# Embedding products of all pairs in plain fp32 as loaded, in place of products of rounded parts

## The chip, the cores and the metric

The kernel runs on all 8 cores of one Trainium2 chip. Every core executes the same program on inputs whose sequences are ordered differently, and there is no traffic between the cores. The metric is the device time of the slowest core in microseconds, as the median of several runs. PE is the tensor engine, PEld its weight loads, DVE the vector engine, ACT the scalar engine, POOL the GpSimd engine and SP the engine that issues the plain DMAs.

## What is computed

Sixteen sequences of 128 tokens pass through one layer. The part that the change touches is the first line, the adaptive embedding `h`; the rest follows on it.

```python
# tokens x: (16, 128); width 256; 16 heads of 16
out = einsum('nh,dh->nd', head_emb[clip(x)], head_w)          # tokens below 2500, rows of 256
out = where(mask_i, einsum('nh,hd->nd', emb_i[idx], lin_i), out)   # three tails, rows of 64, 64, 16
h = out.reshape(16, 128, 256)

n = layernorm(h); Q, K, V = heads(n @ Wq.T + bq), heads(n @ Wk.T + bk), heads(n @ Wv.T + bv)
k = softmax(Q K^T / 4)                                        # one landmark for each token
inv = iterative_inverse(k, 6)        # its start is scaled by a maximum over all sequences and heads
h = h + heads_merged(k @ inv @ (k @ V))
h = h + ffn(layernorm(h))            # quantised products, depthwise convolution, silu
```

## The kernel before

**Tiling.** A core owns 2 of the 16 sequences. Since the start of the inverse is scaled by a maximum over all sequences, each core computes the embedding, the query and key projections and the softmax of all 16, and goes on with its own two alone. Sequences are worked on in 8 pairs. A pair has 4 units: a unit is 8 heads of one sequence. The two owned sequences are pair 5.

**One pair.** POOL gathers the embedding rows of a sequence into `emb`; a tail row is spread by masks into its place ("placing", L423), so that a sequence is 128 tokens by 512 values, of which the last 128 are tails that are zero but for one slot. PE transposes them in four blocks of 128x128 (step "T", L556) and multiplies them by the embedding weights (step "H", L572 and L575). DVE takes the statistics (L1072) and normalises (L1093), PE transposes the result of the pair (step "X", L585), and projects it to queries ("Q") and keys ("K", L595 and L598). For each unit PE computes scores (L628), DVE their row maximum (L1143), ACT the exponentials (L897), DVE the reciprocal of their sums (L1158), and PE the column sums (L639).

**Two forms of product.** For pairs 0 and 1 (`PLAIN = 2`) the embeddings and weights are used as fp32, as they were loaded: 4 matmuls of 128x128 by 128x256 in each "H" step (L572). For pairs 2 to 7, operand `a` is split into an upper part, `a` rounded to the type fp32r, and a lower part, `a` minus the upper one; the product is upper by upper, upper by lower and lower by upper (`TERMS`). The fourth chunk keeps both of its parts in one tile, in different rows, so it needs two terms and not three: 3 + 3 + 3 + 2 = 11 matmuls (L575).

**Who makes the parts.** `round_weights(x)` on ACT (L906) and `split_weights` on DVE (L435) make the parts of three pieces of weights: `x = 0` the embedding weights, 1 the query weights, 2 the key and value weights. For each transposed sequence, ACT writes the upper part (`embT_round`, L871) and DVE the lower part (`run_front` of a "T" step, L1112) in two instructions. The query and key products of pairs 2 to 7 use the same scheme; ACT writes the upper part of the normalised rows (L885), DVE the lower one (L1106).

**Order of the work.** All of it is written out by hand. `FIRST_STEPS` orders the first steps on PE. From unit 3 on there is one slot for each unit: PE runs the scores of the next unit, the column sums of the one before, and then the steps that the table `FRONT` puts at this place ahead of their pair. In four slots these are: X and the first H; the first T and the second H; Q and the second T; K. The tables `STATS_AT`, `NORM_AT`, `LOWER_AT` and so on do the same for DVE. T, X, Q, K and V steps write two PSUM banks in turn (`bank_uses`), and a step waits until the use of its bank before it has been copied out; for a T step that was the second of DVE's subtractions.

**After the pairs** come the inversion of the 32 owned matrices (L729 and L735) and the feed-forward part. The change does not touch them.

Of the kernel before, what the change touches and what calls it, by code (L numbers as in the profile page):

```python
# [25 lines left out]
L = 128  # L26
# [18 lines left out]
LOW_ROWS = slice(TAIL_W, 2 * TAIL_W)  # L45
# [31 lines left out]
STATS_AT, NORM_AT, H_COPY_AT, LOWER_AT, X_LOWER_AT, Q_COPY_AT, K_COPY_AT = -9, -8, -7, (-13, -11), -6, -4, -2  # L77
# [35 lines left out]
def lm_tower(nc, tok, head_emb, tail_emb, wcat, wq, wk, wv, bq, bk, bv,  # L113
             w1, w2, conv_w, conv_b, out):
    with ExitStack() as ctx:
# [13 lines left out]
        w_parts = [sb(f"w_part{x}", [128, WCH, D], F32R) for x in range(2)]  # L129
# [25 lines left out]
        embT = [[sb(f"embT{i}{x}", [128, 4, PT], F32R) for x in range(2)] for i in range(2)]  # L155
# [32 lines left out]
        xT_plain = G[:, :, :, :, :].rearrange("p o j i l -> p (o j i l)")[:, PLAIN * 4 * PT:(PLAIN * 4 + KC) * PT].rearrange("p (c t) -> p c t", c=KC)  # L188
        embT_plain = [G[:, :, :, :, :].rearrange("p o j i l -> p (o j i l)")[:, p * 4 * PT:(p + 1) * 4 * PT].rearrange("p (c t) -> p c t", c=4) for p in range(PLAIN)]
# [54 lines left out]
        w_split_last = sem("w_split_last")  # L244
        w_low_zeroed = sem("w_low_zeroed")
# [11 lines left out]
        embT_rounded = sem("embT_rounded")  # L257
# [101 lines left out]
        def w_pieces(w):  # L359

            return w[:, 0:4, :], w[:, WQ_AT:WK_AT, :], w[:, WK_AT:WCH, :]

        def emb_chunks(x, step):

            _, part, p = step
            upper, lower = (t[:, :, part * L:(part + 1) * L] for t in embT[p % 2])
            ps = bank_of(step).rearrange("p (c t) -> p c t", c=4)
            if x == 0:
                return [(embT_plain[p][:, :, part * L:(part + 1) * L] if p < PLAIN else upper, ps)]
            return [(lower[:, 0:3, :], upper[:, 0:3, :], ps[:, 0:3, :]), (upper[LOW_ROWS, 3, :], upper[LOW_ROWS, 3, :], ps[LOW_ROWS, 3, :])]  # L370
# [61 lines left out]
        def split_weights(queue, engine, x):  # L432

            queue.wait_ge(w_rounded, x + 1)
            engine.tensor_tensor(w_pieces(w_parts[1])[x], w_pieces(w_whole)[x], w_pieces(w_parts[0])[x].bitcast(F32),  # L435
                                 ALU.subtract).then_inc(w_split if x < 2 else w_split_last, 1)
# [97 lines left out]
        def _(pe):  # L534
# [12 lines left out]
            def run_front(step):  # L547
# [10 lines left out]
                elif kind == "H":  # L558
# [7 lines left out]
                    if part == 0 and p == PLAIN:  # L566
                        pe.wait_ge(w_split, 1)
                        pe.wait_ge(w_low_zeroed, 1)
# [1000 lines left out]
```

## Time and profile before

| | us |
|---|---|
| median of 3 runs | 268.47 (268.29 to 268.84) |
| the profiled execution | 267.67 |
| its span on the slowest core, core 7 | 265.8 |
| spans of cores 0 to 4 | 260.8 to 261.5 |
| PE, DVE, ACT, POOL busy on core 7 | 248.6, 196.6, 170.8, 60.3 |

A row of the profile names the source line, the engine, the operation and the tiles written and read. A tile that shares its memory with another is named by the owner: the weights as loaded (`w_whole`) are `E`, the plain transposed embeddings of pairs 0 and 1 are `G`, the placed embeddings are `space`. Matmuls overlap, so the mean duration of one is longer than the distance between two; the distance is read from the chain of work or from the starts.

### The profile page before, as it was taken

The numbers are of one execution on the slowest core, as the hardware profiler recorded it, in microseconds if no ns is written. First come the engines' busy times: TensorE is split into PE (matmuls) and PEld (weight loads), VectorE is DVE, ScalarE is ACT, GpSimd is POOL, SyncE is SP. The second block draws the span as 40 slices with busy tenths as digits, with TensorE's granted clock in tenths as the row PEclk, the third lists the DMA queues.
The fourth block names the chain that finished last, engine by engine and source line by source line (L and its number), as shares of the span: only waits on it lengthen the run. The fifth ranks groups of instructions, "written<-read, shape, count | busy, mean of one in ns | idle before, by whom it ended". The sixth has DMA issues, their size and how long they took to land.

```text
span 265.8 us, 6457 instructions; the slowest of 8 cores (260.8 to 265.8 us)
## 1 busy us (share of the span) xinstructions
PE 248.6 (94%) x2467; PEld 211.3 (79%) x2467; DVE 196.6 (74%) x442; ACT 170.8 (64%) x659; POOL 60.3 (23%) x79
## 2 busy tenths in 40 slices
PE   8689798999899999999999999999999999999894
PEld 8578586777677787767777799999859999985792
DVE  6624799676879877887888587999847698674775
ACT  1211485698797959989998866666636668563050
POOL 6737787876101010116300000000000000000000
PEclk9989999999999999999999999999999999999999
DMA  3011200000000000000000630000000000000000
GB/s 80 4 41 45 66 4 5 3 4 2 4 2 1 2 0 4 0 2 4 0 2 0 195 126 2 0 2 0 2 0 2 4 0 2 0 2 20 2 1 20
DMA packets 5118, 4.38 MB, mean 16 GB/s; under 512 B 1980, under 2 KB 4832, under 8 KB 5088
## 3 DMA queue, kind: packets, MB, share of 16 engines
q1 hardware_dynamic: 3808, 3.83, 4.9%
q0 software_dynamic: 1280, 0.15, 0.5%
q8 instruction: 19, 0.31, 0.5%
q14 instruction: 11, 0.09, 0.1%
HBM read 6.19 MB, written 0.26 MB: 24 GB/s over the span
## 4 chain that ended last, share of the span: by engine, by line
PE 71%; ACT 11%; DVE 8%; issue 5%; another core or an unknown queue 2%; DMA 2%; SPq 0%; DVEq 0%
PE sc L735 13%; PE sc L729 13%; PE sc L628 9%; ACT e_buf L897 6%; PE pair L575 5%; PE one L639 5%; PE pair L598 3%; PE sc L747 3%; PE pair L669 2%; PE one L556 2%; PE sc L572 2%; DMA E<-in_wcat 2%; PE sc L754 2%; PE pair L572 2%
## 5 line engine op out<-in xcount | busy, mean ns | idle before, releaser
L897 ACT ACTIVATE e_buf<-sc,nmax 128x128 f32<-128x128 f32 x224 | 79.2, 411 | 3.1 <-DVE nmax L1143 3.0
L897 ACT ACTIVATION_READ_ACCUMULATOR e_buf<-sc,nmax 128x1 f32 x224 | 56.0, 251 | 0.0
L1143 DVE TENSOR_REDUCE nmax<-sc 128x8 f32<-128x1024 f32 x32 | 39.0, 1219 | 5.8 <-PE sc L628 3.0
L628 PE MATMUL sc<-qk_space 32*128 32x256 f32 x256 | 36.2, 399 | 2.7 <-ACT e_buf L897 1.6
L735 PE MATMUL sc<-space,e_buf 128*128 128x128 f32 x320 | 38.0, 276 | 0.2 <-DVE space L1300 0.2
L729 PE MATMUL sc<-E 128*128 128x128 f32 x320 | 37.5, 276 | 0.1
L735 PEld LDWEIGHTS sc<-space,e_buf 128*128 128x128 f32 x320 | 36.7, 192 | 0.4 <-DVE space L1300 0.4
L729 PEld LDWEIGHTS sc<-E 128*128 128x128 f32 x320 | 36.5, 192 | 0.5 <-DVE E L1269 0.3
L1300 DVE SCALAR_TENSOR_TENSOR space<-E,e_buf 128x512 f32<-128x512 f32 x40 | 27.2, 690 | 11.2 <-ACT e_buf L953 11.1
L957 ACT ACTIVATE E<-sc 128x512 f32<-128x512 f32 x40 | 23.9, 597 | 13.8 <-PE sc L735 13.7
L953 ACT ACTIVATE e_buf<-sc 128x512 f32<-128x512 f32 x40 | 23.9, 598 | 12.5 <-PE sc L729 12.5
L628 PEld LDWEIGHTS sc<-qk_space 32*128 32x128 f32 x256 | 22.6, 184 | 8.9 <-issue 6.2
L532 POOL TENSOR_TENSOR rstd<-rstd,half 128x1 f32<-128x1 f32 x2 | 1.2, 588 | 117.2 <-DVE rstd L1350 117.2
L575 PE MATMUL pair<-w_part,embT 128*128 128x256 f32 x132 | 18.8, 290 | 0.0
L639 PE MATMUL one<-e_buf,rz 128*32 128x128 f32 x448 | 18.0, 279 | 0.7 <-DVE rz L1158 0.7
L478 POOL DMA_INDIRECT space<-in_head_emb,idx_head x16 | 17.1, 1069 | 6.9 <-POOL tails L430 3.2
L639 PEld LDWEIGHTS one<-e_buf,rz 128*32 128x32 f32 x448 | 10.5, 109 | 9.6 <-issue 7.8
L484 POOL DMA_INDIRECT tails<-in_tail_emb,idx_tail x16 | 16.8, 1049 | 4.2 <-issue 4.2
L575 PEld LDWEIGHTS pair<-w_part,embT 128*128 128x128 f32 x132 | 16.5, 189 | 0.6 <-issue 0.5
L498 POOL TENSOR_TENSOR rstd<-rstd,half 128x2 f32<-128x2 f32 x8 | 5.8, 724 | 48.2 <-DVE rstd L1084 47.6
L598 PE MATMUL pair<-xT,w_part 128*128 128x256 f32 x96 | 13.4, 289 | 0.0
L598 PEld LDWEIGHTS pair<-xT,w_part 128*128 128x128 f32 x96 | 11.8, 188 | 1.6 <-issue 1.4
(203 smaller groups left out, 401.4 us busy)
## 6 DMA issues: line engine op xcount, KB each, us to landing
qk_space<-in_w SPq DMA_DIRECT2D x2, 1024.0 KB, 9.5
E<-in_wcat SPq DMA_DIRECT2D x1, 512.0 KB
space<-in_head_emb,idx_head POOLq DMA_INDIRECT x16, 3.2
tails<-in_tail_emb,idx_tail POOLq DMA_INDIRECT x16, 2.4
E<-in_wk SPq DMA_DIRECT2D x1, 256.0 KB, 2.7
E<-in_wq SPq DMA_DIRECT2D x1, 256.0 KB
E<-in_wv SPq DMA_DIRECT2D x1, 256.0 KB
out<-y_out SPq DMA_DIRECT2D x2, 128.0 KB, 2.2
```

Of the source, the lines that this page charges most:

```text
L478: nc.gpsimd.indirect_dma_start(out=emb[:, n, 0:HEAD_W], out_offset=None, in_=head_emb, in_offset=bass.IndirectOffsetOnAxis(ap=idx_head[:, ...
L575: mm = pe.matmul(h_of(p, part), embT[p % 2][x][:, c, cols], w_parts[y][:, c, :], start=(c == 0 and x + y == 0), stop=(c == 3 and y == 1))
L598: mm = pe.matmul(ps[:, t * PT:(t + 1) * PT], w_parts[x][:, at + c, t * 128:(t + 1) * 128], xT[y][:, c, :], start=(c == 0 and x + y == 0), ...
L628: mm = pe.matmul(sc[:, j, t * 2 * L:(t + 1) * 2 * L], qT[p % 3][r, t, i * L:(i + 1) * L], kT[p % 3][r, t, :, i * L:(i + 1) * L], start=Tru ...
L639: mm = pe.matmul(one1[CW * k:CW * (k + 1), o:o + L], row_window(at, h), e[:, h, :], start=(at == 0 and h < 4), stop=(at == NUNITS - 1), sk ...
L729: mm = pe.matmul(sc[:, g, i * L:(i + 1) * L], E[:, b, g, i, :], E[:, b, g, i, :], start=True, stop=True)
L735: mm = pe.matmul(sc[:, g, i * L:(i + 1) * L], Q[:, g, i, :], W[:, g, i, :], start=True, stop=True)
L897: ins = act_e.activation(e[:, h, :], sc[:, j, o:o + L], ACT.Exp, bias=nmax[:, at % 2, h:h + 1], accum_out=rsum[:, at % 2, h:h + 1])
L953: act_e.activation(Q[:, g, :, :], sc[:, g, :].rearrange("p (i l) -> p i l", i=GH), ACT.Copy).then_inc(q_copied, 1)
L957: act_e.activation(E[:, b, g, :, :], sc[:, g, :].rearrange("p (i l) -> p i l", i=GH), ACT.Copy, scale=0.25).then_inc(e_copied, 1)
L1143: dve.tensor_reduce(nmax[:, at % 2, :], sc[:, 2 * u:2 * u + 2, :].rearrange("p j (i l) -> p (j i) l", i=4), AX.X, ALU.max, negate=True).th ...
L1300: dve.scalar_tensor_tensor(out=W[:, g, :, :], in0=E[:, b, g, :, :], scalar=3.0, in1=Q[:, g, :, :], op0=ALU.mult, op1=ALU.add).then_inc(w_r ...
```

## The change

The embedding products of all pairs take the plain form. The transposed embeddings become plain fp32 tiles, two of them in turn, which ACT alone copies; DVE's lower parts of embeddings and of their weights, ACT's rounding of these weights and the zeroing of some rows go, with their semaphores. The tiles `w_parts` hold the query, key and value weights alone, and their pieces are renumbered. The order of the steps on PE stays.

```diff
@@ -74,7 +73,7 @@
 
 
 FRONT = [("V", 0, -5), ("K", 0, -4), ("X", 0, -7), ("Q", 0, -5), ("T", 0, -14), ("T", 1, -13), ("H", 0, -11), ("H", 1, -10)]
-STATS_AT, NORM_AT, H_COPY_AT, LOWER_AT, X_LOWER_AT, Q_COPY_AT, K_COPY_AT = -9, -8, -7, (-13, -11), -6, -4, -2
+STATS_AT, NORM_AT, H_COPY_AT, X_LOWER_AT, Q_COPY_AT, K_COPY_AT = -9, -8, -7, -6, -4, -2
 LAST_AT = {"X": 21, "Q": 22, "K": 23}
 LAST_COPY_AT = {"X": 22, "Q": 23, "K": 24}
 FIRST_GRAM = 24
@@ -126,7 +125,7 @@
         minus = sb("minus", [1, 128])
         parity = sb("parity", [128, 2])
 
-        w_parts = [sb(f"w_part{x}", [128, WCH, D], F32R) for x in range(2)]
+        w_parts = [sb(f"w_part{x}", [128, 3 * KC, D], F32R) for x in range(2)]
         bq_sb = sb("bq_sb", [128, KC])
         bk_sb = sb("bk_sb", [128, KC])
         bv_sb = sb("bv_sb", [128, D])
@@ -152,7 +151,7 @@
 
         space = sb("space", [128, NB * ROW])
         emb = space[:, :].rearrange("p (n c) -> p n c", n=NB)
-        embT = [[sb(f"embT{i}{x}", [128, 4, PT], F32R) for x in range(2)] for i in range(2)]
+        embT = [sb(f"embT{i}", [128, 4, PT]) for i in range(2)]
         stats = sb("stats", [128, 2, 6])
         mv = sb("mv", [128, 2, 2])
         rstd = sb("rstd", [128, 2, 2])
@@ -185,8 +184,7 @@
         vec = sb("vec", [128, NG, GH, VW])
         G = sb("G", [128, OWN, NG, GH, L])
         E = sb("E", [128, OWN, NG, GH, L])
-        xT_plain = G[:, :, :, :, :].rearrange("p o j i l -> p (o j i l)")[:, PLAIN * 4 * PT:(PLAIN * 4 + KC) * PT].rearrange("p (c t) -> p c t", c=KC)
-        embT_plain = [G[:, :, :, :, :].rearrange("p o j i l -> p (o j i l)")[:, p * 4 * PT:(p + 1) * 4 * PT].rearrange("p (c t) -> p c t", c=4) for p in range(PLAIN)]
+        xT_plain = G[:, :, :, :, :].rearrange("p o j i l -> p (o j i l)")[:, 0:KC * PT].rearrange("p (c t) -> p c t", c=KC)
         w_whole = E[:, :, :, :, :].rearrange("p o j i l -> p (o j i l)")[:, 0:WCH * D].rearrange("p (c n) -> p c n", c=WCH)
 
         Q = e_buf[:, :, :, :].rearrange("p b h l -> p (b h) l").rearrange("p (j i) l -> p j i l", j=NG)
@@ -358,16 +353,7 @@
 
         def w_pieces(w):
 
-            return w[:, 0:4, :], w[:, WQ_AT:WK_AT, :], w[:, WK_AT:WCH, :]
-
-        def emb_chunks(x, step):
-
-            _, part, p = step
-            upper, lower = (t[:, :, part * L:(part + 1) * L] for t in embT[p % 2])
-            ps = bank_of(step).rearrange("p (c t) -> p c t", c=4)
-            if x == 0:
-                return [(embT_plain[p][:, :, part * L:(part + 1) * L] if p < PLAIN else upper, ps)]
-            return [(lower[:, 0:3, :], upper[:, 0:3, :], ps[:, 0:3, :]), (upper[LOW_ROWS, 3, :], upper[LOW_ROWS, 3, :], ps[LOW_ROWS, 3, :])]
+            return w[:, 0:KC, :], w[:, KC:3 * KC, :]
 
         def place_of(step):
 
@@ -432,8 +418,8 @@
         def split_weights(queue, engine, x):
 
             queue.wait_ge(w_rounded, x + 1)
-            engine.tensor_tensor(w_pieces(w_parts[1])[x], w_pieces(w_whole)[x], w_pieces(w_parts[0])[x].bitcast(F32),
-                                 ALU.subtract).then_inc(w_split if x < 2 else w_split_last, 1)
+            engine.tensor_tensor(w_pieces(w_parts[1])[x], w_pieces(w_whole[:, WQ_AT:WCH, :])[x], w_pieces(w_parts[0])[x].bitcast(F32),
+                                 ALU.subtract).then_inc(w_split, 1)
 
         block = ctx.enter_context(nc.Block())
 
@@ -563,17 +549,9 @@
                         pe.wait_ge(xhat_ready, p)
                         if p == OWN_PAIR + 1:
                             pe.wait_ge(h_copied, OWN)
-                    if part == 0 and p == PLAIN:
-                        pe.wait_ge(w_split, 1)
-                        pe.wait_ge(w_low_zeroed, 1)
                     for c in range(4):
                         cols = slice(part * L, (part + 1) * L)
-                        if p < PLAIN:
-                            mm = pe.matmul(h_of(p, part), embT_plain[p][:, c, cols], w_whole[:, c, :], start=(c == 0), stop=(c == 3))
-                        else:
-                            for x, y in TERMS if c < 3 else TERMS[0:2]:
-                                mm = pe.matmul(h_of(p, part), embT[p % 2][x][:, c, cols], w_parts[y][:, c, :],
-                                               start=(c == 0 and x + y == 0), stop=(c == 3 and y == 1))
+                        mm = pe.matmul(h_of(p, part), embT[p % 2][:, c, cols], w_whole[:, c, :], start=(c == 0), stop=(c == 3))
                     mm.then_inc(h_ready, 1)
                 elif kind == "X":
 
@@ -695,7 +673,6 @@
                 for step in front_of(at):
                     if step == ("Q", 0, PLAIN):
                         pe.wait_ge(w_split, 2)
-                        pe.wait_ge(w_split_last, 1)
                     run_front(step)
                 k = at - FIRST_GRAM
                 if 1 <= k <= NOWN:
@@ -860,16 +837,15 @@
         def _(sc_eng):
             act_e = sc_eng
 
-            def embT_round(step):
+            def embT_copy(step):
 
                 _, part, p = step
                 act_e.wait_ge(embT_ready, 2 * p + part + 1)
-                if p >= PLAIN + 2:
+                if p >= 2:
 
                     act_e.wait_ge(h_ready, PAIR * (p - 2) + part + 1)
-                for dst, src in emb_chunks(0, step):
-                    ins = act_e.activation(dst, src, ACT.Copy)
-                ins.then_inc(embT_copied if p < PLAIN else embT_rounded, 1)
+                act_e.activation(embT[p % 2][:, :, part * L:(part + 1) * L], bank_of(step).rearrange("p (c t) -> p c t", c=4),
+                                 ACT.Copy).then_inc(embT_copied, 1)
 
             def x_round(step):
 
@@ -900,34 +876,33 @@
 
             def round_weights(x):
 
-                act_e.wait_ge(*((wa_loaded, 16) if x == 0 else (wq_loaded, 32) if x == 1 else (wv_loaded, 32)))
-                if x == 2:
+                act_e.wait_ge(*((wq_loaded, 32) if x == 0 else (wv_loaded, 32)))
+                if x == 1:
                     act_e.wait_ge(wk_loaded, 32)
-                act_e.activation(w_pieces(w_parts[0])[x], w_pieces(w_whole)[x], ACT.Copy).then_inc(w_rounded, 1)
-
+                act_e.activation(w_pieces(w_parts[0])[x], w_pieces(w_whole[:, WQ_AT:WCH, :])[x], ACT.Copy).then_inc(w_rounded, 1)
+
+            embT_copy(("T", 0, 0))
+            embT_copy(("T", 1, 0))
+            embT_copy(("T", 0, 1))
+            embT_copy(("T", 1, 1))
+            x_round(("X", 0, 0))
             round_weights(0)
-            embT_round(("T", 0, 0))
-            embT_round(("T", 1, 0))
-            embT_round(("T", 0, 1))
-            embT_round(("T", 1, 1))
-            x_round(("X", 0, 0))
+            embT_copy(("T", 0, 2))
+            x_round(("X", 0, 1))
+            embT_copy(("T", 1, 2))
             round_weights(1)
-            embT_round(("T", 0, 2))
-            x_round(("X", 0, 1))
-            embT_round(("T", 1, 2))
-            round_weights(2)
             exps(0)
             exps(1)
-            embT_round(("T", 0, 3))
-            embT_round(("T", 1, 3))
+            embT_copy(("T", 0, 3))
+            embT_copy(("T", 1, 3))
             exps(2)
             x_round(("X", 0, 2))
-            embT_round(("T", 0, 4))
+            embT_copy(("T", 0, 4))
             for at in range(FIRST_SLOT, NUNITS):
                 exps(at)
                 for step in front_of(at):
                     if step[0] == "T":
-                        embT_round(step)
+                        embT_copy(step)
                     if step[0] == "X":
                         x_round(step)
 
@@ -1045,7 +1020,7 @@
             ins.then_inc(mask_steps, 1)
             dve.wait_ge(mask_steps, 1)
 
-            dve.memset(masks[:, 0:PAIR * PLAIN, 3, :], 0.0).then_inc(masks_ready, 1)
+            dve.memset(masks[:, :, 3, :], 0.0).then_inc(masks_ready, 1)
             for p in range(1, ZEROED):
                 zero(dve, p)
             dve.wait_ge(ident_ready, 1)
@@ -1058,9 +1033,6 @@
             dve.wait_ge(parity_ready, 1)
             dve.wait_ge(masks_ready, 1)
             place(dve, dve, 0)
-            split_weights(dve, dve, 0)
-            dve.wait_ge(w_split, 1)
-            dve.memset(w_parts[1][LOW_ROWS, 3, :].bitcast(F32), 0.0).then_inc(w_low_zeroed, 1)
             place(dve, dve, 1)
 
             def ln_stats(p, i):
@@ -1105,12 +1077,6 @@
                     dve.wait_ge(xT_rounded, p - PLAIN + 1)
                     dve.tensor_tensor(xT[1][:, :, :], bank_of(step).rearrange("p (c t) -> p c t", c=KC), xT[0][:, :, :].bitcast(F32),
                                       ALU.subtract).then_inc(xT_copied, 1)
-                elif kind == "T":
-
-                    dve.wait_ge(embT_rounded, 2 * (p - PLAIN) + step[1] + 1)
-                    for dst, upper, src in emb_chunks(1, step):
-                        ins = dve.tensor_tensor(dst, src, upper.bitcast(F32), ALU.subtract)
-                    ins.then_inc(embT_copied, 1)
                 elif kind == "Q":
                     dve.wait_ge(qk_ready, place_of(step))
                     if p >= 3:
@@ -1184,11 +1150,9 @@
             run_front(("K", 0, 0))
             ln_norm(1)
             run_front(("Q", 0, 0))
-            run_front(("T", 0, 2))
-            run_front(("T", 1, 2))
             rowmax(0)
+            split_weights(dve, dve, 0)
             split_weights(dve, dve, 1)
-            split_weights(dve, dve, 2)
             rowmax(1)
             run_front(("K", 0, 1))
             ln_stats(2, 0)
@@ -1196,11 +1160,9 @@
             ln_variance(2)
             recip(0)
             run_front(("Q", 0, 1))
-            run_front(("T", 0, 3))
             recip(1)
             rowmax(2)
             ln_norm(2)
-            run_front(("T", 1, 3))
             rowmax(3)
             run_front(("X", 0, 2))
             ln_stats(3, 0)
@@ -1221,9 +1183,6 @@
                     ln_norm(p)
                 if at == OWN_PAIR * PU + H_COPY_AT:
                     h_copy()
-                p = pair_at(at, LOWER_AT[1])
-                if p is not None:
-                    run_front(("T", 1, p))
                 if at == LAST_AT["X"]:
                     run_front(("K", 0, NPAIRS - 2))
                 for kind in LAST_COPY_AT:
@@ -1241,9 +1200,6 @@
                     st_copy(k - 1)
                 if at + 1 < NUNITS:
                     rowmax(at + 1)
-                p = pair_at(at, LOWER_AT[0])
-                if p is not None:
-                    run_front(("T", 0, p))
                 p = pair_at(at, X_LOWER_AT)
                 if p is not None and p < NPAIRS - 1:
                     run_front(("X", 0, p))
```

On PE, the stretch of slots 5 and 6, in which the two sequences of pair 4 are multiplied. First the kernel before:

```order
L628 MATMUL sc<-qk_space 128x256 x4
L639 MATMUL one<-e_buf,rz 32x128 x8
L585 MATMUL one<-ident,xhat 128x128 x4
L575 MATMUL pair<-w_part,embT 128x256 x11
L628 MATMUL sc<-qk_space 128x256 x4
L639 MATMUL one<-e_buf,rz 32x128 x8
L556 MATMUL pair<-ident,space 128x128 x4
L575 MATMUL pair<-w_part,embT 128x256 x11
```

and the changed kernel, in which the lines of the same steps are L606, L617, L563, L542 and L554:

```order
L606 MATMUL sc<-qk_space 128x256 x4
L617 MATMUL one<-e_buf,rz 32x128 x8
L563 MATMUL one<-ident,xhat 128x128 x4
L554 MATMUL pair<-E,embT 128x256 x4
L606 MATMUL sc<-qk_space 128x256 x4
L617 MATMUL one<-e_buf,rz 32x128 x8
L542 MATMUL pair<-ident,space 128x128 x4
L554 MATMUL pair<-E,embT 128x256 x4
```

Each group of 11 matmuls is one of 4, which reads the weights as loaded; nothing is moved.

On DVE, the stretch between the query copy of pair 1 and the row maximum of unit 3. Before:

```order
L1120 TENSOR_SCALAR qk_space<-one,bq_sb 128x256 x2
L1112 TENSOR_TENSOR embT<-pair,embT 128x3x128
L1112 TENSOR_TENSOR embT<-pair,embT 64x128
L1158 RECIPROCAL rz<-rsum 128x8
L1143 TENSOR_REDUCE nmax<-sc 128x8
L1093 TENSOR_SCALAR xhat<-pair,mv,rstd 128x256 x2
L1112 TENSOR_TENSOR embT<-one,embT 128x3x128
L1112 TENSOR_TENSOR embT<-one,embT 64x128
L1143 TENSOR_REDUCE nmax<-sc 128x8
```

and the same stretch of the changed kernel:

```order
L1086 TENSOR_SCALAR qk_space<-one,bq_sb 128x256 x2
L1124 RECIPROCAL rz<-rsum 128x8
L1109 TENSOR_REDUCE nmax<-sc 128x8
L1065 TENSOR_SCALAR xhat<-pair,mv,rstd 128x256 x2
L1109 TENSOR_REDUCE nmax<-sc 128x8
```

The four subtractions are gone, and the row maxima stand directly behind the reciprocal and the normalisation.

## Rows read from the trace of the kernel before

**Rows 1.** The list of cores: span and mean granted TensorE clock.

```profile
core 4: 261.5 us, clock 1.000
core 7: 265.8 us, clock 0.992
```

**Rows 2.** Part 1 of the page: busy us (share of the span) x instructions.

```profile
PE 248.6 (94%) x2467; PEld 211.3 (79%) x2467; DVE 196.6 (74%) x442; ACT 170.8 (64%) x659; POOL 60.3 (23%) x79
```

**Rows 3.** Part 4 of the page: the chain that ended last, by engine.

```profile
PE 71%; ACT 11%; DVE 8%; issue 5%; another core or an unknown queue 2%; DMA 2%; SPq 0%; DVEq 0%
```

**Rows 4.** That chain in order of time: start us, us, what (core 7).

```profile
25.21 1.73 PE pair L595 x8
...
74.92 1.31 PE pair L575 x11
76.23 1.06 PE sc L628 x8
...
154.01 3.84 PE sc L729 x32
```

**Rows 5.** Products of source lines L575 and L572: count, ns min/median/max, starts, forms.

```profile
L575 PE MATMUL pair<-w_part,embT x132: 274/281/470, 32.8 to 109.7; 128*128 128x256 f32 x132
...
L572 PE MATMUL pair<-E,G x16: 379/379/483, 20.1 to 24.8; 128*128 128x256 f32 x16
```

**Rows 6.** DVE's instructions by line and form: busy us, mean ns, idle before.

```profile
L1112 DVE TENSOR_TENSOR embT<-one,embT 128x384 fp32r<-128x384 f32 x8 | 4.3, 537 | 0.4 <-ACT embT L871 0.4
...
L435 DVE TENSOR_TENSOR w_part<-E,w_part 128x1024 fp32r<-128x1024 f32 x2 | 2.4, 1218 | 0.0
L1112 DVE TENSOR_TENSOR embT<-one,embT 64x128 fp32r<-64x128 f32 x8 | 2.4, 294 | 0.1
```

**Rows 7.** PE, order of time: projections and transposes behind them (start, us, idle before).

```profile
66.15 1.68 PE L598 MATMUL one<-xT,w_part 128*128 128x256 f32 x12
...
68.39 0.66 PE L556 MATMUL pair<-ident,space 128*128 128x128 f32 x4 [0.56 <-DVE embT L1112]
...
81.32 1.67 PE L598 MATMUL pair<-xT,w_part 128*128 128x256 f32 x12
82.99 0.66 PE L556 MATMUL one<-ident,space 128*128 128x128 f32 x4
...
97.59 1.68 PE L598 MATMUL pair<-xT,w_part 128*128 128x256 f32 x12
99.10 0.60 PE L556 MATMUL one<-ident,space 128*128 128x128 f32 x4
```

**Rows 8.** PE and DVE in order of time around the scores of unit 2.

```profile
40.76 1.13 PE L628 MATMUL sc<-qk_space 32*128 32x256 f32 x8
...
41.49 0.86 DVE L1112 TENSOR_TENSOR embT<-pair,embT 128x384 fp32r<-128x384 f32 x2 [0.19 <-ACT embT L871]
...
42.63 1.22 DVE L1143 TENSOR_REDUCE nmax<-sc 128x8 f32<-128x1024 f32 x1
...
44.91 0.63 PE L585 MATMUL pair<-ident,xhat 128*128 128x128 f32 x4 [0.79 <-issue]
```

**Rows 9.** In order of time: ACT's copy of a sequence, PE's scores behind the exponentials.

```profile
83.69 0.60 ACT L871 ACTIVATE embT<-one 128x512 fp32r<-128x512 f32 x1 [1.80 <-PE one L556]
...
87.23 1.13 PE L628 MATMUL sc<-qk_space 32*128 32x256 f32 x8 [0.34 <-ACT e_buf L897]
```

**Rows 10.** Order of time of the first stage, core 7.

```profile
11.11 0.60 ACT L871 ACTIVATE G<-pair 128x512 f32<-128x512 f32 x1 [3.29 <-remote]
...
31.73 1.13 PE L628 MATMUL sc<-qk_space 32*128 32x256 f32 x8 [0.34 <-issue]
```

**Rows 11.** The same on core 4.

```profile
9.54 0.60 ACT L871 ACTIVATE G<-pair 128x512 f32<-128x512 f32 x1 [2.67 <-PE pair L556]
...
27.30 1.13 PE L628 MATMUL sc<-qk_space 32*128 32x256 f32 x8 [0.34 <-DVE qk_space L1120]
```

**Rows 12.** Stretches of core 7: busy us (x), granted clock, DMA share, GB/s.

```profile
14.00:16.00 2.00, 2.00 (x9) 1.72 (x9) 0.70 (x2) 0.00 (x0) 1.73 (x2) 0.51 0.04 3
```

More of the change, by code:

```diff
@@ L44 @@
 ROW = HEAD_W + SLOTS * TAIL_W
-LOW_ROWS = slice(TAIL_W, 2 * TAIL_W)
 WQ_AT, WK_AT, WV_AT = 4, 4 + KC, 4 + 2 * KC
@@ L243, in lm_tower @@
         w_split = sem("w_split")
-        w_split_last = sem("w_split_last")
-        w_low_zeroed = sem("w_low_zeroed")
         ident_ready = sem("ident_ready")
@@ L256, in lm_tower @@
         embT_ready = sem("embT_ready")
-        embT_rounded = sem("embT_rounded")
         embT_copied = sem("embT_copied")
@@ L597, in run_front @@
                             for x, y in TERMS if p >= PLAIN else ():
-                                mm = pe.matmul(ps[:, t * PT:(t + 1) * PT], w_parts[x][:, at + c, t * 128:(t + 1) * 128], xT[y][:, c, :],
+                                mm = pe.matmul(ps[:, t * PT:(t + 1) * PT], w_parts[x][:, at - WQ_AT + c, t * 128:(t + 1) * 128], xT[y][:, c, :],
                                                start=(c == 0 and x + y == 0), stop=(c == KC - 1 and x == 1))
@@ L606, in run_front @@
                             for x, y in TERMS:
-                                mm = pe.matmul(ps[:, o * D:(o + 1) * D], xT[x][:, c, o * L:(o + 1) * L], w_parts[y][:, WV_AT + c, :],
+                                mm = pe.matmul(ps[:, o * D:(o + 1) * D], xT[x][:, c, o * L:(o + 1) * L], w_parts[y][:, WV_AT - WQ_AT + c, :],
                                                start=(c == 0 and x + y == 0), stop=(c == KC - 1 and x == 1))
```

## The prediction, made before the changed kernel ran

> **What bounds the kernel now.** I read first the spans of the cores, since the time is that of the slowest core, then the busy shares, then the chain of work that ended last, and last the rows in order of time around every step that the diff touches. Cores 0 to 4 end at about 261 us and cores 5 to 7 up to 265.8 us [rows 1]. The profiled execution took 267.67 us, 1.87 more than the span of core 7; the median of the runs shown, 268.47, is 0.80 above it. I add what I find to the median.
>
> PE is busy for 94% of the span, DVE for 74%, ACT for 64% [rows 2], and 71% of the chain is PE's, 8% DVE's [rows 3]. That alone does not say that a longer product costs its full length. The rows in order do: in a middle slot, one product of a sequence's embedding follows on the transposes, and the scores follow on the product with no gap, at 74.92, 76.23 and so on [rows 4]. PE is an in-order queue that is full there. Once per pair it is not: the scores at 87.23 wait 0.34 us for the exponentials [rows 9].
>
> **The products of pairs 2 to 7.** This is the large term. Before, a sequence's product is 11 matmuls, and there are 132 of them, so 12 sequences; each line of 11 takes 1.31 us of the chain [rows 4, 5], 119 ns a matmul. The new form is already in the trace, since pairs 0 and 1 use it: the source line has 16 records for two sequences that write the tile `pair`, so 8 records for 4 matmuls, two for each [rows 5]. Queued behind other work, 8 such records (there a key projection of the same shape and type) take 1.73 us of the chain [rows 4], 216 ns a record. So each sequence costs 1.73 - 1.31 = **0.42 us more**, though its matmuls fall from 11 to 4, and 12 of them cost 5.04 us. The bounds of this price are close, as both forms have rows of the same shape. What no row shows is a plain product with scores right behind it. Half a rounded matmul, 0.06 us, is what I allow for that joint either way: 0.36 to 0.48, so 4.3 to 5.8 us in all.
>
> The same question can be put to the Trainium skill. Its page "FP8 and Floating Point Precision", section TensorE Precision Notes, says that true FP32 takes 4 passes through the array. By that, 4 matmuls are 16 passes against 11, and if a pass cost what one rounded matmul does, a sequence would grow by 5 x 0.119 = 0.6 us and the whole by 7.1 us. The trace has the plain form cheaper than that, at two records of 216 ns a matmul, and the measurement decides.
>
> **What the longer product moves.** Behind each product on PE stand the scores of the next unit, and behind these DVE's row maximum and ACT's exponentials. A core that has PE as its bound moves as a whole. I looked for cover in two places. ACT has room: before the copy of the second transposed sequence at 83.69 it is idle for 1.80 us, because the transposes stand behind the query projection on PE [rows 9]. The wait of 0.34 us at 87.23 does not take up the growth either: the copy and the exponentials that it waits for start from those same transposes, which come later by as much as PE does. So the products of pairs 3 to 7 cost their full 10 x 0.42 = 4.2 us.
>
> **What is taken from DVE.** Each sequence's lower part was two subtractions, 0.54 and 0.29 us [rows 6], 0.85 in sequence; 12 of them are 10 us of DVE's busy time, and the subtraction of the embedding weights, which goes too, is another 1.22 us [rows 6]. DVE carries only 8% of the chain, so most of this buys nothing. It buys something in three places:
>
> - Units 2 and 3. The row maximum of unit 2 starts at 42.63, while its scores, started at 40.76, end at 41.89; the subtraction of sequence (0,3) at 41.49 stands between [rows 8]. The normalisation of pair 2 and PE's transposes at 44.91 follow on that row maximum. Without the subtraction, and with two longer products ahead, the scores end at 41.89 + 0.84 = 42.73 and the maximum starts right behind them, at about 42.8. The transposes so move by about 0.15 and not by 0.84 us: 0.7 us is given back.
> - The transposes of the second sequence need the bank of the first one's, which a subtraction emptied late, and the new ACT copy empties early. A query projection takes 1.51 us to the start of the transposes where nothing is late (97.59 to 99.10). It takes 2.24 at 66.15 and 1.67 at 81.32 [rows 7]. That is 0.73 and 0.16 us given back on core 7; the first follows on a delay of that core, and for a core without it I count the smaller amount twice, 0.3 us.
> - The early removal of the lower weights: nothing. ACT's rounding of the embedding weights ends well before its first copy, and DVE's next placing of tails is followed on PE by transposes that stand behind the first sequence's product anyway.
>
> The copies stay as they are: ACT's copy of a transposed sequence takes 0.60 us with either type of target [rows 9, 10]. The rounding and splitting of the query, key and value weights stay and keep their place. SP's and POOL's queues are untouched; the removed waits of PE on the split weights had long been met.
>
> **The sum.** Core 7: 5.04 - 0.7 - 0.73 - 0.16 = +3.5 us. A core without the delay: 5.04 - 0.7 - 0.3 = +4.0. The profiled execution would go to 271.2 to 271.7 us. I take +3.8 on the median: **272.3 us**, 1.4% slower.
>
> **The rivals.**
>
> *The early delay goes away (chance 0.10).* On core 7 ACT's first copy starts at 11.11, 3.29 us after its last work and 1.5 later than on core 4; PE idles, and behind that its granted clock stands at 0.51, that is 1.2 of 2.4 GHz, and the first scores start at 31.73 in place of 27.30 [rows 10 to 12]. That is 4.4 us, nearly the whole distance between the cores. The rows do not say what ACT waits for. The change takes ACT's first instruction pair out just ahead of that copy, so the delay may fall elsewhere or vanish. Then the slowest core is like core 4, 4.3 us earlier, and the result is 268.47 - 4.3 + 4.0 = 268.2, about as before; with slightly more given back than I count it is faster. The point from which this decides is whether the first copy starts before 10 us and the scores before 28 on all eight cores. Against it: three cores of eight have such a delay, at two different copies, and the three runs lie within 0.55 us, so they all have it.
>
> The Trainium skill's page "Runtime: NRT & Kernel Launch", section Instruction fetch mechanics, says that an engine's instructions are fetched in blocks of 16 KiB and that crossing into a new one is mostly hidden. If ACT's delay were such a crossing, the removed instructions would shift it by a few places; no row here shows a fetch.
>
> *The growth is partly hidden (0.08).* If PE's waits on ACT once per pair were on an ACT bound of their own, each of four pairs would swallow some 0.34 us [rows 9]: 272.3 - 1.4 = 270.9. Against it: the 1.80 us that ACT idles just before.
>
> *The plain product is dearer here (0.03).* In the middle slots it might be paced as 16 steps of 119 ns, 1.90 us, and not as 8 of 216. Then 12 x 5 x 0.119 = 7.1 us stand in place of 5.0: 274.4 us. Against it: the early rows at 1.73 us [rows 4].
>
> *A further delay (0.07).* An early delay at a second copy of a core that already has one, of the 1.5 us by which core 7's first copy is late [rows 10, 11]: 273.8 us.
>
> That the change does not do what it says is ruled out by the order of instructions: 4 matmuls stand in every place of 11, and no subtraction of embeddings is left.
>
> **How the numbers follow.** My forecast, 271.4 to 273.3, has 0.72. The range is 270.2 to 274.0 us: it takes in the partly hidden case (270.9) and the further delay (273.8), reaches 0.7 below the one and 0.2 above the other, and leaves out the vanished delay, the dearer product and the ends of the price, 0.36 and 0.48, where they fall together with a case at the edge. A difference of 0.2% (0.54 us) is about what a measurement can tell. Faster needs the delay to vanish and more than that: 0.04. Same: 0.06. Slower: 0.90.
>
> **What would show it.** In the profile after: 96 more plain records in place of the 132; the chain's line for them at 1.73 us and not 1.31; the distance from the first scores to the first products of the inversion (31.73 to 154.01, 122.3 us on core 7 [rows 4, 10]) longer by 3.5 to 4.3 us on every core; DVE busy about 11 us less; transposes behind a query projection always at 1.5 us; the row maximum of unit 2 right behind its scores. The prediction is wrong if that distance grows by under 3 us, or if the first scores of the slowest core start 3 us earlier than before.

## The result and the profile after

| | before | after |
|---|---|---|
| median of six runs, us | 268.65 | 272.43 |
| the profiled execution, us | 267.67 | 272.29 |
| span of the slowest core in it | 265.8 (core 7) | 270.5 (core 5) |
| spans of cores 0 to 3 in it | 260.8 to 261.2 | 264.1 to 264.6 |

After takes 1.012 times as long as before (95% interval 1.0085 to 1.0155), which is 3.2 us (2.3 to 4.2). By the medians it is 3.8 us, where +3.8 was forecast. Runs in which cores of one die have a lower clock and a longer span are left out of such ratios: one of the changed kernel, 285.88 us, without which its median is 272.29, and two of the last experiment, 275.46 and 276.37 us.

The total is right. Of its parts, the price of the products is right on every core. What is given back is under-counted by about 0.6 us on a core without an early delay; on the slowest cores two errors of opposite sign, each of 1 to 2 us, partly cancel in the total. The profile after, in the order of [rows 1 to 5]. The list of cores:

```profile
core 5: 270.5 us, clock 0.989
...
core 7: 270.3 us, clock 0.985
```

The busy shares, the chain of core 5 by engine, and the group of the plain products (out<-in, matmuls | busy, mean ns | idle before):

```profile
PE 252.7 (93%) x2431; PEld 211.9 (78%) x2431; DVE 185.5 (69%) x416; ACT 169.7 (63%) x658; POOL 60.2 (22%) x79
...
PE 70%; ACT 9%; issue 8%; DVE 7%; DMA 3%; POOL 3%; SPq 0%; POOLq 0%; ACTq 0%; DVEq 0%
...
L554 PE MATMUL pair<-E,embT 128*128 128x256 f32 x112 | 26.9, 383 | 0.5 <-issue 0.3
```

There are 36 PE records fewer (96 of 216 ns for 132 of 119 ns) and 4.1 us more of PE's time; DVE is busy 11.1 us less, as forecast (core 7 before, core 5 after). PE's share of the chain is 70% where it was 71%, and DVE's falls by one point [rows 3]: most of what DVE lost was not on the path.

The chain of work of core 5, in time (start us, us, what), in a middle slot:

```profile
77.13 0.59 PE pair L563 x4
77.72 1.73 PE pair L554 x8
79.45 1.06 PE sc L606 x8
```

A plain product takes 1.73 us between its neighbours, with scores straight behind it (77.72 + 1.73 = 79.45), where a rounded one took 1.31 [rows 4]. The joint that no row of before showed costs nothing that these rows show.

**One distance for every core.** The start of the first scores lies behind whatever happens early; the first product of the inversion lies behind all pairs. The time between the two is the price of the change in the pairs, free of the early part. Rows in order of time, PE of core 0, before and then after:

```profile
27.73 1.13 PE L628 MATMUL sc<-qk_space 32*128 32x256 f32 x8 [0.34 <-ACT G L883]
...
148.98 3.84 PE L729 MATMUL sc<-E 128*128 128x128 f32 x32
```

```profile
27.74 1.13 PE L606 MATMUL sc<-qk_space 32*128 32x256 f32 x8 [0.34 <-ACT G L859]
...
152.49 3.84 PE L706 MATMUL sc<-E 128*128 128x128 f32 x32
```

121.25 us have become 124.75, that is +3.50. The same difference of starts for each core, with the start of the first scores ahead of it:

| core | 0 | 1 | 2 | 3 | 4 | 5 | 6 | 7 |
|---|---|---|---|---|---|---|---|---|
| first scores, before | 27.73 | 27.91 | 27.57 | 27.64 | 27.30 | 31.98 | 30.65 | 31.73 |
| first scores, after | 27.74 | 27.40 | 27.63 | 28.00 | 28.84 | 33.93 | 30.47 | 33.70 |
| distance, before | 121.25 | 121.26 | 121.57 | 121.28 | 122.41 | 121.91 | 122.15 | 122.28 |
| distance, after | 124.75 | 124.77 | 124.69 | 124.72 | 124.74 | 124.72 | 124.67 | 124.75 |

Before, the distance differed by up to 1.2 us from core to core. After, it is the same on all eight within 0.1 us: no wait that only some cores have is left in it. So it grew by 3.1 to 3.5 us on cores 0 to 3, and by 2.3 to 2.8 on cores 4 to 7. On core 5 the rest of the growth, 2.0 us, came before the first scores (31.98 to 33.93), and so did 2.0 on core 7.

**Where the 3.50 us of core 0 come from.** I followed the same step in both traces, each time counted from the first scores of its kernel. The lag of after behind before:

| behind | lag, us | step |
|---|---|---|
| the two products of pair 2 | 0.84 | +0.84 |
| transposes of pair 2's normalised rows | 0.15 | -0.69 |
| the two products of pair 3 | 0.98 | +0.83 |
| the two products of pair 4 | 1.82 | +0.84 |
| transposes of the second sequence of pair 5 | 1.62 | -0.21 |
| the two products of pair 5, then the same transposes for pair 6 | 2.25 | +0.86, -0.23 |
| the two products of pair 6, then the same for pair 7 | 2.86 | +0.85, -0.24 |
| the two products of pair 7 | 3.72 | +0.86 |
| start of the inversion | 3.50 | -0.24 |

Twelve products add 5.08 us, 0.42 each. The given-back amounts are 0.69 at pair 2, 0.68 in three waits for a bank of the transposes (the profile prints no idle time for them; the first two experiments below show that they hang on the subtractions), and 0.24 at the start of the inversion: 1.6 us in all. Rounding and small drifts make up the last 0.02 to 0.03.

The 0.69 can be read in the two chains of core 0 around unit 2. Before, the chain goes through the first sequence's copy and both subtractions before it reaches the row maximum:

```profile
36.39 0.45 PE pair L556 x4
...
36.87 0.61 ACT embT L871
...
37.50 0.48 DVE embT L1112
...
38.07 0.29 DVE embT L1112
...
38.63 1.23 DVE nmax L1143
39.85 0.92 DVE xhat L1093 x2
...
40.90 0.63 PE pair L585 x4
```

After, though the two products ahead are 0.84 longer, the chain stays on PE, and the transposes L563 start at 41.06, 0.16 later than 40.90; the row maximum and the normalisation now fit beside PE's column sums, transposes and scores:

```profile
37.67 1.06 PE sc L606 x8
...
39.90 1.06 PE sc L606 x8
...
41.06 0.63 PE pair L563 x4
```

And the transposes behind a query projection, PE of core 5, in the first two places of [rows 7]:

```profile
69.74 1.67 PE L576 MATMUL one<-xT,w_part 128*128 128x256 f32 x12
71.25 0.60 PE L542 MATMUL pair<-ident,space 128*128 128x128 f32 x4
...
84.97 1.66 PE L576 MATMUL pair<-xT,w_part 128*128 128x256 f32 x12
86.47 0.60 PE L542 MATMUL one<-ident,space 128*128 128x128 f32 x4
```

1.51 and 1.50 us, where core 7 before had 2.24 and 1.67.

### The profile page after: what moved, and what is told of

Read it like the earlier page. It is cut to its first block, busy times and chain, and to the rows that moved or that the text cites. A ratio compares the mean times of both kernels' runs of the same rounds, so it can differ in the third digit from the quotient of the medians.

```text
span 270.5 us, 6360 instructions; the slowest of 8 cores (264.1 to 270.5 us)
## 1 busy us (share of the span) xinstructions
PE 252.7 (93%) x2431; PEld 211.9 (78%) x2431; DVE 185.5 (69%) x416; ACT 169.7 (63%) x658; POOL 60.2 (22%) x79
## 4 chain that ended last, share of the span: by engine, by line
PE 70%; ACT 9%; issue 8%; DVE 7%; DMA 3%; POOL 3%; SPq 0%; POOLq 0%; ACTq 0%; DVEq 0%
PE sc L712 13%; PE sc L706 12%; PE sc L606 10%; PE pair L554 8%; ACT e_buf L873 5%; PE one L617 5%; PE pair L576 3%; PE sc L724 3%; PE pair L647 2%; PE sc L731 1%; DMA tails<-in_tail_emb,idx_tail 1%; POOL tails L470 1%; POOL space L464 1%; PE one L633 1%; PE one L576 1%
## 5 line engine op out<-in xcount | busy, mean ns | idle before, releaser
L606 PE MATMUL sc<-qk_space 32*128 32x256 f32 x256 | 36.2, 399 | 2.4 <-ACT e_buf L873 1.4
L1256 DVE SCALAR_TENSOR_TENSOR space<-E,e_buf 128x512 f32<-128x512 f32 x40 | 27.2, 689 | 11.2 <-ACT e_buf L928 11.1
L606 PEld LDWEIGHTS sc<-qk_space 32*128 32x128 f32 x256 | 22.5, 184 | 10.6 <-issue 9.1
L554 PE MATMUL pair<-E,embT 128*128 128x256 f32 x112 | 26.9, 383 | 0.5 <-issue 0.3
L554 PEld LDWEIGHTS pair<-E,embT 128*128 128x128 f32 x112 | 20.2, 190 | 3.6 <-issue 1.0
L617 PE MATMUL one<-e_buf,rz 128*32 128x128 f32 x448 | 18.0, 279 | 0.7 <-DVE rz L1124 0.7
L617 PEld LDWEIGHTS one<-e_buf,rz 128*32 128x32 f32 x448 | 10.5, 109 | 9.8 <-issue 8.1
L847 ACT ACTIVATE embT<-one 128x512 f32<-128x512 f32 x9 | 5.4, 595 | 17.5 <-PE one L542 10.7
```

What stands on the lines that cost most here:

```text
L554: mm = pe.matmul(h_of(p, part), embT[p % 2][:, c, cols], w_whole[:, c, :], start=(c == 0), stop=(c == 3))
L606: mm = pe.matmul(sc[:, j, t * 2 * L:(t + 1) * 2 * L], qT[p % 3][r, t, i * L:(i + 1) * L], kT[p % 3][r, t, :, i * L:(i + 1) * L], start=Tru ...
L617: mm = pe.matmul(one1[CW * k:CW * (k + 1), o:o + L], row_window(at, h), e[:, h, :], start=(at == 0 and h < 4), stop=(at == NUNITS - 1), sk ...
L1256: dve.scalar_tensor_tensor(out=W[:, g, :, :], in0=E[:, b, g, :, :], scalar=3.0, in1=Q[:, g, :, :], op0=ALU.mult, op1=ALU.add).then_inc(w_r ...
```

## The experiments

Four kernels ran. The first two ask what DVE's missing subtractions are worth, each from its own side; the other two ask what the early delay on cores 5 and 7 hangs on.

**DVE's subtractions put back into the changed kernel.** The plain products stay. For each sequence of pairs 2 to 7 DVE again runs two subtractions of the old shapes, behind ACT's copy; they write a tile that nobody reads, and gate the bank and the product as before.

```diff
+        low = [sb(f"low{i}", [128, 4, PT]) for i in range(2)]
...
+                    for rows, cs in ((slice(0, 128), slice(0, 3)), (slice(64, 128), slice(3, 4))):
+                        ins = dve.tensor_tensor(low[p % 2][rows, cs, cols], ps[rows, cs, :], embT[p % 2][rows, cs, cols], ALU.subtract)
+                    ins.then_inc(embT_copied, 1)
```

> The changed kernel with DVE's two subtractions of every sequence of pairs 2 to 7 put back at their old places, written to a spare tile that nothing reads; the banks and the products wait for them as before. The embedding weights stay unsplit. I measure the distance from the first scores to the first products of the inversion on each core, 121.3 us before and 124.7 us after where nothing is delayed. Theory A (a plain product costs 0.42 us more, 5.0 us for 12, and what DVE no longer does gives 1.6 back): 126.3 us, some 1.6 more than after. Theory B (DVE's work was hidden, and a plain product costs only 3.4 / 12 = 0.28 us): 124.7 us, as after.

Measured: 272.13 us in one execution, with spans of 265.5 to 266.4 on cores 0 to 3, where the changed kernel has 264.1 to 264.6. The distance, PE of core 0:

```profile
27.53 1.13 PE L608 MATMUL sc<-qk_space 32*128 32x256 f32 x8 [0.34 <-ACT G L861]
...
153.57 3.84 PE L708 MATMUL sc<-E 128*128 128x128 f32 x32
```

126.04 us on core 0, and 126.02 to 126.11 on all eight: 1.3 us longer than after, and near the 126.3 of theory A, which had no term for the 0.24 us at the start of the inversion. Its chain on core 0 shows where the first 0.7 of it goes:

```profile
37.02 0.45 PE pair L544 x4
...
37.50 0.60 ACT embT L849
...
38.13 0.48 DVE low L1089
...
38.70 0.29 DVE low L1089
...
39.26 1.23 DVE nmax L1120
40.48 0.91 DVE xhat L1067 x2
...
41.53 0.63 PE pair L565 x4
```

It is the chain of before again: copy, two subtractions, row maximum, normalisation. The rest comes in the three places of the bank waits, 0.20, 0.22 and 0.24 us. So DVE's relief buys 1.3 us in the changed kernel, and the slower products alone cost 126.04 - 121.25 = 4.8 us over before; with the 0.24 us at the start of the inversion, which this kernel does not lose either, that is the 5.04 of the sum.

**DVE's subtractions taken out of the kernel before.** The 11 rounded matmuls stay. For pairs 3 to 7 DVE no longer makes the lower parts of the transposed embeddings; ACT's rounding alone gates bank and product. One more copy by ACT, ahead of the first scores, fills the lower tile of the odd pairs once. The products of those pairs read lower parts that are not their sequence's own, so what is computed is changed.

```diff
-                ins.then_inc(embT_copied if p < PLAIN else embT_rounded, 1)
+                ins.then_inc(embT_rounded if p == PLAIN else embT_copied, 1)
...
+            act_e.activation(embT[1][1][:, :, :], w_whole[:, 0:4, :], ACT.Copy)
...
+                elif kind == "T" and p > PLAIN:
+                    pass
```

> The kernel before without the subtractions of pairs 3 to 7: the 11 rounded products stay, ACT's copy alone releases the bank and the product, and the lower part that these products read is that of pair 2, or a rounded copy of weights, and not the sequence's own. Same distance. Theory A: 121.3 - 1.6 = 119.7 us. Theory B: 121.3 us. If the part given back exists only where the products are longer, 121.3 too, while the run with the subtractions put back shows 126.3.

Measured: 266.93 us in one execution, spans of 258.8 to 259.8 on cores 0 to 3. PE of core 0:

```profile
27.55 1.13 PE L628 MATMUL sc<-qk_space 32*128 32x256 f32 x8 [0.34 <-ACT G L883]
...
147.20 3.84 PE L729 MATMUL sc<-E 128*128 128x128 f32 x32
```

119.65 us, and 119.63 to 119.68 on cores 0 to 3: 1.6 less than before, as theory A had it. The two experiments close the sum from both sides. From this kernel to the changed one DVE has no subtraction of pairs 3 to 7 in either, and the products are nearly all that differs: 124.75 - 119.65 = 5.10, as 12 x 0.42 says. The gain of a kernel that keeps the rounded products and drops these subtractions, 1.6, is the same that was given back in the changed one, 0.69 + 0.68 + 0.24, and it comes in the same places: 0.70 at pair 2, then 0.22, 0.21 and 0.25 at the bank waits, and 0.23 at the start of the inversion.

**ACT's rounding of the embedding weights put back.** The early delay was the larger open question. In the kernel before, ACT rounds the embedding weights first; in the changed kernel, ACT's first work after its start is the copy of the first transposed sequence. This kernel lets ACT round the weights into a spare tile ahead of it, as before.

```diff
+            act_e.wait_ge(wa_loaded, 16)
+            act_e.activation(w_spare[:, :, :], w_whole[:, 0:4, :], ACT.Copy)
             embT_copy(("T", 0, 0))
```

> The changed kernel with one thing put back: ACT rounds the embedding weights (into a spare tile) ahead of its first copy of a transposed sequence, as before. The first scores start at 27.3 to 28 us on cores without an early delay, at 31.7 to 32.0 on the slowest cores before and near 34 after. Theory A (the early delay on ACT is longer when ACT has done nothing ahead of its first copy): the slowest core starts its scores 2 us earlier than after, near 32, and the time is some 270.5 us. Theory B (the delay is what it is on these cores, from run to run): 33 to 34 us, and 272.4 us.

Measured over four runs: 272.54 us (271.82 to 273.0), 1.0123 of before (1.0084 to 1.0162), the same as without it. ACT of core 5 in order of time:

```profile
6.62 1.06 ACT L886 ACTIVATE w_spare<-E 128x1024 fp32r<-128x1024 f32 x1 [4.59 <-DMA E<-in_wcat]
11.81 0.60 ACT L848 ACTIVATE embT<-pair 128x512 f32<-128x512 f32 x1 [4.13 <-remote]
17.71 0.60 ACT L848 ACTIVATE embT<-one 128x512 f32<-128x512 f32 x1 [5.31 <-remote]
```

The rounding is there and both copies are late all the same; its first scores are at 34.71 us, while those of core 7 are at 31.42, as before the change. The slowest core and the time are close to those of theory B: the missing instruction is not what lengthens the delay.

**ACT kept busy.** If the delay came from ACT's idling, a row of short copies into a spare tile should remove it: 11 ahead of the first copy, 3 ahead of each of the next three.

```diff
+            act_e.wait_ge(ones_ready, 1)
+            busy(BUSY[0])
             embT_copy(("T", 0, 0))
+            busy(BUSY[1])
             embT_copy(("T", 1, 0))
```

> The changed kernel with ACT kept busy ahead of its first four copies: 11 copies of a constant tile before the first and 3 before each other one, each waiting for the one before it, 0.6 us each. If the delay comes from ACT standing idle in a long wait, the first scores start at 28 us on all eight cores and the slowest span falls by 4 to 5 us, to 265.5, 268 us in all. If it does not, the slowest span stays at 269 to 271 us, 272.4 us in all, or somewhat longer where the added copies end after the transposes.

Measured: two of its four runs took 270.98 and 271.36 us, about 1 us under the changed kernel, too few to rest on; the other two are those left out above. ACT of core 5 in the one with a profile:

```profile
10.84 1.95 ACT L890 ACTIVATE spare<-ones 128x512 f32<-128x512 f32 x3
16.25 0.60 ACT L850 ACTIVATE embT<-one 128x512 f32<-128x512 f32 x1 [3.47 <-remote]
```

ACT was busy until 12.8 us and then waited 3.47 us for something that the profile does not name, up to 16.25 us, where on core 0 of the changed kernel the second copy starts at 12.70. Its first scores stand at 31.02 us on core 5 and 32.62 on core 7, earlier than 33.93 and 33.70 but still 3 to 5 us behind core 0. The expected 28 us on all cores did not come. In this kernel and the one above, the distance from the first scores to the inversion is 124.66 to 124.80 us on every core, as in the changed kernel, so the early part is all that differs. That ACT idles is not the cause of the whole delay; whether it is part of it, two runs cannot say. The cause stays open.

Not tried: the plain form in some of the pairs alone, and a version that is faster than both. The lag table suggests one, since pair 2 gave back 0.69 of its 0.84; its worth stays an argument.

## Why the prediction was right, and where it was not

**The price of a product: right.** The 0.42 us, read from a key projection of the same shape and type and not from the changed code, held in all twelve places (5.08 measured, 5.04 predicted). The Trainium skill's page "FP8 and Floating Point Precision", section TensorE Precision Notes, gives true FP32 four passes through the array; the estimate made from it, with a pass at the price of one rounded matmul, was 7.1 us. The trace does not agree with that estimate: the chain has 1.73 us a product and not 1.90, and the first two experiments give 5.0 (4.79 + 0.24) and 5.1 us for the twelve.

**No cover behind ACT: right.** The lag grows by 0.83 to 0.86 with each pair's two products, pairs 3 to 7 alike, and the wait for the exponentials stays: 0.34 us before [rows 9] and 0.34 after, on core 5:

```profile
90.64 1.13 PE L606 MATMUL sc<-qk_space 32*128 32x256 f32 x8 [0.34 <-ACT e_buf L873]
```

That row alone could be taken as slack of PE. It is not, since what it waits for hangs on PE's own earlier steps and moves with them.

**Units 2 and 3: right.** 0.7 forecast, 0.69 measured; X moved by 0.15, as forecast.

**The waits for the bank of the transposes: mis-sized.** This is the term of the sum that was too small for a core without the early delay: I counted 0.3 us, the smaller amount of [rows 7] twice. It is 0.68: one of 0.21 to 0.24 in each of the slots of pairs 5, 6 and 7. I had taken the distance of 1.51 us from 97.59 to 99.10 as "nothing late". After has 1.42 there on core 5:

```profile
101.71 1.58 PE L576 MATMUL pair<-xT,w_part 128*128 128x256 f32 x12
103.13 0.60 PE L542 MATMUL one<-ident,space 128*128 128x128 f32 x4
```

The distance is 1.41 us without the subtractions of pairs 3 to 7 and 1.52 with them put back, both on core 0. So a small part of the row that I used as a yardstick was itself a wait.

**The start of the inversion: not foreseen.** 0.24 us. Before, DVE's first product of the inversion idled for 0.27 us behind its own small copy; after, it follows with a gap of 0.03. DVE of core 0, before and then after:

```profile
147.75 0.16 DVE L1262 COPY ninvc<-one 128x1 f32<-128x1 f32 x1 [0.51 <-PE one L715]
148.18 1.41 DVE L1269 SCALAR_TENSOR_TENSOR E<-G,ninvc,ident 128x512 f32<-128x512 f32 x2 [0.27 <-DVE ninvc L1262]
```

```profile
151.49 0.16 DVE L1218 COPY ninvc<-one 128x1 f32<-128x1 f32 x1 [0.51 <-PE one L692]
151.68 1.42 DVE L1225 SCALAR_TENSOR_TENSOR E<-G,ninvc,ident 128x512 f32<-128x512 f32 x2
```

The gap is absent in both experiments on DVE's subtractions: the one has the subtractions with plain products, the other rounded products without the subtractions of pairs 3 to 7. So neither of the two brings it alone, and what it comes from was not found. With it, a core without the delay grows by 3.5 and not by the 4.0 of the sum.

**Core 7 in the pairs: wrong by 1 us.** +3.5 was forecast and +2.47 came (122.28 to 124.75). The step that failed is the list of what is given back. Followed from step to step as above, core 7 gets back 0.69 us at pair 2 (0.7 counted), 0.77 at the transposes at 68.39 (0.73 counted) and 0.23 at those at 82.99 (0.16 counted). Three amounts were not on the list: 0.24 at the transposes for pair 7, 0.24 at the start of the inversion, and 0.38 at the scores at 64.52. Before, these waited for exponentials that stood behind a late ACT; the transposes at 68.39 waited for a subtraction that stood behind a late row maximum of DVE:

```profile
60.98 0.60 ACT L885 ACTIVATE xT<-one 128x512 fp32r<-128x512 f32 x1 [1.24 <-remote]
...
63.39 1.23 DVE L1143 TENSOR_REDUCE nmax<-sc 128x8 f32<-128x1024 f32 x1 [2.14 <-remote]
```

By the prediction's own sign, a distance that grows by under 3 us, it is wrong on cores 4 to 7 (2.3 to 2.8), and the 3.5 to 4.3 us that it gave for every core came on two of the eight.

Before, cores 4 to 7 lost 0.7 to 1.2 us in the pairs against core 0, most of it (0.6 to 1.0) in front of the same transposes. Part of this I treated as time that stays; it went on all four. With the subtractions put back the cores are alike too (126.02 to 126.11), and with the rounded products and fewer subtractions they are not (119.65 on core 0, 120.58 and 120.55 on cores 5 and 7). So it is the longer products on PE that cover it: a DVE or ACT that is late has longer to catch up. Both waits above have a fellow under plain products. Core 4 after waits 1.19 us at 58.97 in front of the same copy of ACT, and its distance is 124.74 all the same. And with the subtractions put back, core 7 starts the same row maximum late, at 65.64 after an idle time of 2.13 us where core 6 has 0.98, and its distance is 126.10 against 126.03.

**The early part: wrong.** The sum has no term for it; the rivals had its vanishing (0.10) and a further delay of 1.5 us (0.07). What came is nearest to the latter: first scores 2.0 us later on cores 5 and 7 and 1.5 on core 4, while those of cores 0 to 3 moved by -0.5 to +0.4. It is not that rival as it was written: on core 5 the long wait moved from the first copy to the second, on core 7 it stayed at the first and grew. ACT of core 5 and of core 7 after, and of core 0 beside them:

```profile
10.37 0.60 ACT L847 ACTIVATE embT<-pair 128x512 f32<-128x512 f32 x1 [8.35 <-PE pair L542]
17.76 0.60 ACT L847 ACTIVATE embT<-one 128x512 f32<-128x512 f32 x1 [6.79 <-remote]
```

```profile
13.41 0.60 ACT L847 ACTIVATE embT<-pair 128x512 f32<-128x512 f32 x1 [11.38 <-remote]
```

```profile
9.59 0.60 ACT L847 ACTIVATE embT<-pair 128x512 f32<-128x512 f32 x1 [7.57 <-PE pair L542]
12.70 0.60 ACT L847 ACTIVATE embT<-one 128x512 f32<-128x512 f32 x1 [2.52 <-PE one L542]
```

The late copy is only part of the delay. On core 7 it comes 3.8 us behind that of core 0, and the first scores 6.0 us behind. In between PE has idled, and then its granted clock stands at 0.50, that is 1.2 of 2.4 GHz. PE of core 7, and the stretch behind it (busy us of PE, PEld, DVE, ACT, POOL, granted clock, DMA share, GB/s):

```profile
14.06 3.78 PE L554 MATMUL sc<-E,embT 128*128 128x256 f32 x8 [4.14 <-issue]
...
14.00:16.00 2.00, 1.94 (x5) 1.59 (x6) 0.00 (x0) 0.00 (x1) 1.73 (x2) 0.50 0.03 5
```

The same eight records take 1.99 us on core 0. So some 2 us of core 7's delay are the lower clock, an estimate from these differences. Core 6 after has its first copy only 0.65 us behind core 0's and no wait without a named releaser, yet its clock is at 0.50 from 12 to 14 us and its first scores are 2.7 us late.

A late fetch of ACT's instructions, the other thing that the prediction names, is not what the traces show. The DMA queues of core 7 after, from 0 to 23 us, are these two, and none of the kind `instruction` is among them:

```profile
q1 hardware_dynamic: 1088, 0.80, 13.6%
q0 software_dynamic: 368, 0.04, 1.5%
```

The delay differs from execution to execution, and this profiled pair shows more growth than the runs do, 4.7 us of span. Over the runs, the slowest core's span was 265.2 to 268.1 us before, with the median at 266.7 over eight, and 269.9 to 271.0 after, median 270.5 over five. That is 3.8 more. If the delayed cores grow in the pairs as in the traces, by 2.5 to 2.8, about 1 us is left for a longer delay; this is an estimate, as the runs without a trace do not show the parts.

**The total.** 272.3 was forecast, 272.43 measured. The pairs grew by up to 1 us less on the slowest core, and its early part by about as much more. The first half of this is an error of size, the second an effect that I had as a rival only. That the two come out within 0.2 us of the forecast is luck. So is the last digit: the six runs of before spread over 2.7 us (267.76 to 270.45), not over the 0.55 us of the three that I had, and a difference of 0.2% was more than such a measurement can tell.

## What to carry to other kernels

- Read the price of a new form from a row of the same shape and type that stands in a full queue of the kernel before, as the chain's time from neighbour to neighbour. Here 4 plain fp32 matmuls (8 records of 216 ns) lose to 11 rounded ones of 119 ns: fewer instructions are not less time.
- Where an in-order engine is full, relief of another one pays only where that engine's work stands directly before a step that the full one waits for: of 11.1 us of DVE's work, 1.3 to 1.6 came back. A yardstick for "nothing late" should be the shortest distance of several, on an undisturbed core.
- Measure a change between two events that all cores pass, and not by the span: here the distance of the changed kernel is the same on eight cores to 0.1 us, while their spans differ by 6.

## What the runs showed of the hardware

In the six traces, waits whose releaser the profile does not know occur only on cores 4 to 7, in every kernel that ran; on cores 0 to 3 there are none. Most are ACT's, before its first, second or third copy of transposed embeddings, up to an idle time of 11.38 us, part of which the transposes take anyway (7.57 on core 0). A few come later, DVE's among them, such as 2.14 us before the row maximum at 63.39 on core 7 of the kernel before. They do not go when ACT is given its former instruction back (4.13 and 5.31 us on core 5), nor when it is kept busy (3.47 us). Behind most of the early ones PE has stood idle, and its granted clock is then 0.50 for 3 us and more, during which eight records of a plain product take up to 3.78 us where they take 1.99 at a clock of 1.00; on core 5 of the kernels with the subtractions put back and with ACT kept busy it stays at 1.00. The slowest core ends 4 to 7 us behind cores 0 to 3 in every kernel. What releases these waits was not found.
